# Attention over head pairs: query-half sums that cross the head border, fills and projections spread, and 64-row score matmuls widened to 128 rows over zeros

**Profile.** How to read it: one execution, slowest core, us unless ns; L and a number is a source line. 1 busy time by engine, 2 the same in 40 slices (tenths; PEclk the granted TensorE clock), 3 DMA queues, 4 the chain that set the end, 5 groups by cost and what they waited for, 6 DMA issues and landing times. The chain is left out here.

```text
span 785.1 us, 8287 instructions; the slowest of 8 cores (774.2 to 785.1 us)
## 1 busy us (share of the span) xinstructions
PE 631.7 (80%) x2610; PEld 459.6 (59%) x2610; DVE 572.6 (73%) x849; ACT 409.9 (52%) x731; POOL 440.8 (56%) x382
## 2 busy tenths in 40 slices
PE   4357688557959999985669899999999998998545
PEld 3237577436748878865555565666666565765322
DVE  4993866523999898983834869687778778786666
ACT  4566655346535343415534756565665757575322
POOL 0330755312695474502513988887887978788610
PEclk9757999776867878877876999999999999999859
DMA  9303224245763535224054323233232330300050
GB/s 260 108 8 118 74 56 130 74 127 169 240 206 92 176 124 153 79 75 114 1 104 75 89 59 77 67 79 73 68 78 73 73 78 21 86 27 17 0 221 27
DMA packets 33738, 74.15 MB, mean 94 GB/s; under 512 B 5744, under 2 KB 10992, under 8 KB 33184
## 3 DMA queue, kind: packets, MB, share of 16 engines
q1 hardware_dynamic: 33696, 73.63, 33.7%
HBM read 62.41 MB, written 4.92 MB: 86 GB/s over the span
## 5 line engine op out<-in xcount | busy, mean ns | idle before, releaser
L1746 DVE TENSOR_TENSOR_SCAN scan_state<-scan_da,scan_state 128x512 f32<-128x512 f32 x64 | 104.6, 1635 | 18.9 <-POOL scan_state L1564 12.3
L1564 POOL TENSOR_TENSOR scan_state<-scan_u,scan_rows_b 128x512 f32<-128x512 f32 x64 | 91.4, 1429 | 0.0
L1584 POOL TENSOR_TENSOR scan_state<-scan_state,scan_rows_c 128x256 f32<-128x256 f32 x64 | 54.5, 852 | 61.2 <-DVE scan_state L1746 61.2
L1586 POOL TENSOR_TENSOR scan_y<-scan_y,scan_state 128x256 f32<-128x256 f32 x64 | 69.1, 1080 | 5.0
L112 POOL TENSOR_TENSOR ffn_wgu<-down_raw,ffn_wgu 128x1024 fp32r<-128x1024 f32 x14 | 38.3, 2736 | 56.3 <-ACT ffn_wgu L960 56.3
L1728 DVE TENSOR_REDUCE pair_nmax<-pair_s 128x1 f32<-128x512 f32 x64 | 43.6, 681 | 35.0 <-PE pair_s L1846 35.0
L1896 PE MATMUL pair_o<-pair_pt,pair_v 128*128 128x512 f32 x128 | 57.7, 594 | 0.1
L1626 ACT ACTIVATE pair_probs<-pair_s,pair_nmax 128x512 f32<-128x512 f32 x64 | 44.0, 688 | 15.2 <-DVE pair_nmax L1728 15.2
L1622 ACT ACTIVATE scan_da<-scan_dt,scan_a_all 128x512 f32<-128x512 f32 x64 | 46.6, 730 | 1.1 <-DVE scan_state L1746 1.1
L1655 ACT COPY pair_pt<-pair_t 128x512 f32<-128x512 f32 x64 | 37.7, 588 | 12.0 <-PE pair_t L1873 12.0
L106 PE MATMUL pair_s<-pair_kn,pair_qn 128*128 128x512 f32 x64 | 32.7, 511 | 11.3 <-DVE pair_qn L1723 9.7
(11 more groups left out here) (364 smaller groups left out, 2037.3 us busy)
## 6 DMA issues: line engine op xcount, KB each, us to landing
down_raw<-in_ffn_w SPq DMA_DIRECT2D x24, 352.0 KB, 3.2
ternary_raw<-in_ffn_w SPq DMA_DIRECT2D x24, 352.0 KB, 4.4
down_raw<-in_ffn_w SPq DMA_DIRECT2D x16, 512.0 KB, 5.0
pair_raw_q<-in_pair_w SPq DMA_DIRECT2D x8, 576.0 KB, 3.8
wq_dram<-ternary_quant SPq DMA_DIRECT2D x24, 176.0 KB, 2.2
wq<-wq_dram SPq DMA_DIRECT2D x3, 1408.0 KB, 9.9
ffn_draw<-in_ffn_w SPq DMA_DIRECT2D x16, 256.0 KB, 4.2
pair_raw_o<-in_pair_w SPq DMA_DIRECT2D x8, 512.0 KB, 4.7
```

What stands on the lines that cost most here:

```text
L1564: pool.tensor_tensor(st[:, m % 3], g.u[:, ct], rows_b[:, n % NROW], ALU.mult).then_inc(s["dbu"], 1)
L1584: pool.tensor_tensor(own, own, rows_c[:, n % NROW], ALU.mult).then_inc(s["z"], 1)
L1586: pool.tensor_tensor(g.y[:, ct], g.y[:, ct], own, ALU.add).then_inc(s["y"], 1)
L1746: dve.tensor_tensor_scan(st[:, n % 3], da[:, n % 2], st[:, n % 3], 0.0, ALU.mult, ALU.add).then_inc(s["scan"], 1)
```

**Starting point.**

| | before |
|---|---|
| three runs, us | 782.34, 786.49, 801.95 (median 786.49) |
| profiled execution, us | 786.88 |
| its span, slowest core (core 3), us | 785.1 |
| granted TensorE clock, cores | 0.865 to 0.876 |
| PE / DVE / ACT / POOL busy over the span | 80% / 73% / 52% / 56% |
| first and last score matmul start, us | 412.0, 716.6 |

**Reference program.**

```python
q = (cq @ Wq_up.T + bq_up).reshape(B, T, H, DN + DR).transpose(0, 2, 1, 3)
q_full = jnp.concatenate([q_nope, _rope(q_rope)], axis=-1)
kvu = (c_kv @ Wkv_up.T + bkv_up).reshape(B, T, H, DN + DV).transpose(0, 2, 1, 3)
k_nope, v = (kvu[..., :DN], kvu[..., DN:])
k_full = jnp.concatenate([k_nope, jnp.broadcast_to(k_rope[:, None], (B, H, T, DR))], axis=-1)
scores = jnp.einsum('bhqd,bhkd->bhqk', q_full, k_full) / float(np.sqrt(DN + DR))
attn = jax.nn.softmax(scores, axis=-1)
out = jnp.einsum('bhqk,bhkd->bhqd', attn, v)
out = out.transpose(0, 2, 1, 3).reshape(B, T, H * DV) @ Wo.T
# beside it, per step of the scan:
state = state * dA + (d * u)[..., None] * b[:, None, :]
y = jnp.einsum('bdn,bn->bd', state, c)
```

**Patch.** The value sum of a head is done in two halves of 256 queries: the first behind the head's fourth quarter, the second in the first quarter of the next head. Its output copy and low part move there as well, and `pair_ot` gets a third slot. The projections of the pair before move from quarters 0 to 3 to quarters 1, 2, 4, 5 (their adds to 2, 3, 5, 6), and each fill of the next pair gets a quarter of its own; the two value fills go to the first quarter of their own pair, so that both heads' keys and queries come before them. The 64-row matmul becomes a 128-row one over all of `qr2` against `g.kr_of[u]`, whose other half is zero; it is written by one more ScalarE copy and two memsets ahead of the stage.

```diff
                 act.copy(g.kr[:], up[NCH][:]).then_inc(s["kr_hi"], 1)
-                act.copy(g.kr_below[DR:], up[NCH][DR:]).then_inc(s["kr_hi"], 1)
+                act.copy(g.kr_of[0][0:DR], up[NCH][0:DR]).then_inc(s["kr_hi"], 1)
+                act.copy(g.kr_of[1][DR:], up[NCH][DR:]).then_inc(s["kr_hi"], 1)
...
                     dve.wait_ge(s["kr"], 5 * t + 4)
                     dve.tensor_copy(kr[:, t, 1], kr[:, t, 0]).then_inc(s["kr"], 1)
+                dve.memset(g.kr_of[0][DR:].bitcast(F32), 0.0)
+                dve.memset(g.kr_of[1][0:DR].bitcast(F32), 0.0)
                 for k in range(KD // 2):
...
-        ot = sb("pair_ot", [P, 2, 2, NT], F32R)
+        ot = sb("pair_ot", [P, 3, 2, NT], F32R)
         nmax, psum_, prec = (sb(f"pair_{n}", [P, NP]) for n in ("nmax", "psum", "prec"))
...
-        split_at = {0: ("kv", 0), 1: ("q", 0), 3: ("q", 1), 4: ("q", 2)}
-        out_bank = (1, 1, 0, 1)
+        split_at = {1: ("q", 0), 2: ("kv", 0), 3: ("q", 1), 4: ("q", 2)}
+        project_at = {1: 0, 2: 1, 4: 2, 5: 3}
+        add_at = {2: 0, 3: 1, 5: 2, 6: 3}
+        out_bank = (1, 0, 1, 0)
         last_bank = gb + sc
-        FILLS = [("qr", 0, 0), ("kn", 0, 0), ("qn", 0, 0), ("kn", 1, 0), ("qn", 1, 0), ("v", 0, 0), ("v", 0, 1)]
-        NF = len(FILLS)
-        HI = [kind != "qr" for kind, _, _ in FILLS]
-        LO = [kind not in ("qr", "v") for kind, _, _ in FILLS]
-        NHI, NLO = sum(HI), sum(LO)
-        QN = [FILLS.index(("qn", u, 0)) for u in range(U)]
-        def side(u, q):
-            order = {1: 3, 3: 4} if u else {0: 0, 2: 1, 3: 2}
-            return [order[q]] if q in order else []
-        def behind(u):
-            return [5, 6] if u else []
+        def fills_of(r, at):
+            more = r + 1 < PAIRS
+            if at == 0:
+                return [("v", 0, r), ("v", 1, r)]
+            if at == 1 and r == 0:
+                return [("qr", 0, 1)]
+            if at in (2, 3, 5, 6) and more:
+                return [(("kn", "qn")[at in (3, 6)], at // NP, r + 1)]
+            if at == 7 and r + 2 < PAIRS:
+                return [("qr", 0, r + 2)]
+            return []
...
+        FIRST = [("qr", 0, 0), ("kn", 0, 0), ("qn", 0, 0), ("kn", 1, 0), ("qn", 1, 0)]
+        FILLS = FIRST + [f for r in range(PAIRS) for at in range(U * NP) for f in fills_of(r, at)]
+        SPLIT = [f for f in FILLS if f[0] != "qr"]
+        place = {f: n for n, f in enumerate(FILLS)}
+        split_place = {f: n for n, f in enumerate(SPLIT)}
+        low_place = {f: n for n, f in enumerate(f for f in SPLIT if f[0] != "v")}
...
-                                    rotary(r + 1)
-                                for f in side(u, q):
-                                    fill(r + 1, f)
+                            if q == 0 and r + u:
+                                output(*divmod(U * r + u - 1, U))
+                            if more_pairs and at == 2:
+                                rotary(r + 1)
+                            for f in fills_of(r, at):
+                                fill(f)
                             if r + 2 < PAIRS and at in split_at:
-                                act.wait_ge(s["f_ps"], NF * (r + 1))
+                                act.wait_ge(s["f_ps"], place["v", 1, r] + 1)
                                 pair_hi(act, g, split_at[at][0], r + 2, split_at[at][1])
...
+                def output(r, u):
+                    dve.wait_ge(s["ot_hi"], U * r + u + 1)
+                    dve.scalar_tensor_tensor(out=ot[:, slot(r, u), 1], in0=ob[0][:], scalar=bias(r, 5 + u),
+                                             in1=ot[:, slot(r, u), 0].bitcast(F32), op0=ALU.add, op1=ALU.subtract).then_inc(s["ot_lo"], 1)
...
+                                tok = add_at[at]
+                                add(r - 1, tok, ob[out_bank[tok]])
                             if more:
                                 scan(n)
                             if more and q:
                                 normalise(n + NP - 1, (u + 1) % U, q - 1)
+                            if q == 0 and r + u:
+                                output(*divmod(U * r + u - 1, U))
                             if more_pairs:
-                                if u == 0 and q == 1:
+                                if at == 1:
                                     rotate_a(r + 1)
                                     rotate_b(r + 1)
-                                if u == 0 and q == 2:
+                                if at == 2:
                                     rotate_lo(r + 1)
-                                for f in side(u, q):
-                                    fill(r + 1, f)
+                            for f in fills_of(r, at):
+                                fill(f)
                         if more:
                             normalise(NP * (U * r + u + 2) - 1, (u + 1) % U, NP - 1)
                         else:
...
             def _(pe):
-                def fill(r, f):
-                    kind, u, x = FILLS[f]
-                    if f < 2:
-                        if r:
-                            pe.wait_ge(s["f_hi"], NHI * r - 1 + f)
-                    elif FILLS[f - 2][0] == "qr":
-                        pe.wait_ge(s["qr_in"], r + 1)
-                    else:
-                        pe.wait_ge(s["f_lo"], NLO * r + sum(LO[:f - 2]) + 1)
-                    if f in (0, 1):
-                        piece = "kv" if f else "q"
-                        pe.wait_ge(s[f"{piece}_lo"], W1_CHUNKS[piece] * (r + 1))
-                    out = gb[(NF * r + f) % 2]
+                def fill(f):
+                    kind, u, r = f
+                    if place[f] >= 2:
+                        before = FILLS[place[f] - 2]
+                        if before[0] == "qr":
+                            pe.wait_ge(s["qr_in"], before[2] + 1)
+                        elif before[0] == "v":
+                            pe.wait_ge(s["f_hi"], split_place[before] + 1)
+                        else:
+                            pe.wait_ge(s["f_lo"], low_place[before] + 1)
...
                     pe.matmul(sc[q % 2][:], qr1[:, r % 2, u, cols], g.kr[:], start=False, stop=False)
-                    lanes = slice(u * DR, (u + 1) * DR)
-                    pe.matmul(sc[q % 2][:], qr2[lanes, r % 2, cols], (g.kr_below if u else g.kr)[lanes], start=False,
-                              stop=True).then_inc(s["s_ps"], 1)
+                    pe.matmul(sc[q % 2][:], qr2[:, r % 2, cols], g.kr_of[u][:], start=False, stop=True).then_inc(s["s_ps"], 1)
                 def project(r, tok, out, heads=range(U)):
...
                     for u in heads:
-                        last = mm3(pe, out[:], [ot[:, u, h, cols] for h in range(2)],
+                        last = mm3(pe, out[:], [ot[:, slot(r, u), h, cols] for h in range(2)],
                                    [W(r, h, OO + u * D, D) for h in range(2)], u == 0, u == U - 1)
                     if heads[-1] == U - 1:
                         last.then_inc(s["w_ps"], 1)
-                for f in range(NF):
-                    fill(0, f)
+                def weighted(r, u, half):
+                    h0 = U * r + u
+                    pe.wait_ge(s["pt_in"], NP * h0 + 2 * half + 2)
+                    if half == 0:
+                        pe.wait_ge(s["f_hi"], split_place["v", 1, r] + 1)
+                        if h0:
+                            pe.wait_ge(s["ot_lo"], h0)
+                        if r:
+                            pe.wait_ge(s["x_add"], NP * (r - 1) + (4 if u else 2))
+                    cols = slice(half * HALF, (half + 1) * HALF)
+                    for k in range(NP):
+                        done = pe.matmul(ob[0][:, cols], v[:, k, u * DV:(u + 1) * DV], pt[:, k, cols], start=k == 0, stop=k == NP - 1)
+                    if half:
+                        done.then_inc(s["o_ps"], 1)
...
                                 scores(r + (u + 1) // U, (u + 1) % U, q)
-                            if u == 0 and r:
-                                used = NP * (r - 1) + (0, 1, 0, 2)[q]
-                                if used:
-                                    pe.wait_ge(s["x_add"], used)
-                                project(r - 1, q, ob[out_bank[q]])
-                            if u and not more_pairs:
-                                project(r, q, last_bank[q], [0])
-                            if more_pairs:
-                                for f in side(u, q):
-                                    fill(r + 1, f)
-                        pe.wait_ge(s["pt_in"], NP * (U * r + u) + NP)
-                        pe.wait_ge(s["f_hi"], NHI * (r + 1))
-                        if U * r + u:
-                            pe.wait_ge(s["ot_lo"], U * r + u)
-                        if u == 0 and r:
-                            pe.wait_ge(s["x_add"], NP * (r - 1) + 3)
-                        for k in range(NP):
```

(133 more changed lines are left out.)

4 lines of the change are left out of this document (1 added, 3 removed).

**Forecast.** The prediction took TensorE to bound the kernel from 412 to 740 us. It summed 24 + 14 - 3 = 35 us, took off 3 us for new collisions, and expected 32 us gained: 754.5 us, between 742 and 768.

**Outcome.** The kernel now needs 0.62% less time.

| | before | after |
|---|---|---|
| median of 20 runs each on the same chips, us | 782.27 | 779.31 |
| ratio, with its 95% interval | | 0.9938 (0.9921 to 0.9955) |
| profiled execution / its span, us | 786.88 / 785.1 | 779.83 / 778.0 |
| PE / DVE / ACT / POOL busy over the span | 80 / 73 / 52 / 56% | 77 / 74 / 53 / 55% |
| one pair in mid stage, us | 40.90 | 40.94 |

The kernel is 0.6% faster, where 4% was forecast (754.5 us against the 786.49 us known then). The last line of the table is the distance between the output copies of one pair's first head and the next's, over three pairs of the profiled cores. It did not move.

What follows compares the result with a forecast made beforehand.

Steps and rivals of the forecast that it cites:

- TensorE bounds the stage, so what it saves is gained: From 412 to 740 us TensorE bounds the kernel: busy 37.11 of 40 us, against GpSimd 32.93 and VectorE 31.48.
- A 128-row matmul in place of the 64-row one saves 0.38 us, 24 us in all, all of it on the path: In the scores, a full-row matmul saves 0.38 us, 64 times: 24 us on TensorE's path, as zero rows add no columns.
- Waits of 3 us a pair for the low part of the queries shrink to a third: TensorE's waits before scores (11.3 us) and value fills (9.5 us), 3 us a pair: a third kept, 14 us gained.
- Halving the value sums costs 3 us in all: In the value sums, halving moves columns and adds four short starts a pair: about 3 us in all against the gain.
- 3 us for new collisions: In a pair of 36.5 us, GpSimd's 33.7 and VectorE's 32.3 us are tied by the scan: 3 us taken off.
- The way to the slower side: VectorE's queue becomes the bound: TensorE waits 3 us at each of 15 head borders, 45 us, near 795 us; slower 0.03.

**Why the forecast missed.**

A pair of heads in mid stage adds up, on the slowest core of each profiled execution, as TensorE's work at full clock + its waits + what the low clock costs. The work is what is left over from the other columns; it has in it the 0.1 to 0.2 us that each wait adds at its ends. All times in us. "Full rows" are the 64-row score matmuls made 128 rows over zeros; "GpSimd narrowed" has its product and sum behind each scan step on 32 of 256 columns, "rotation narrowed" VectorE's rotary operations on 64 of 512; in the last line nine matmuls of the next pair's queries are done twice, 2.1 us ahead of the wait. Of these three the lines show a pair in which the clock held.

| kernel | pair | waits | low clock | work |
|---|---|---|---|---|
| before | 40.9 | 2.9 | 0 | 38.0 |
| before with full rows alone, full-clock pair | 40.2 | 4.9 | 0 | 35.3 |
| after | 40.9 | 3.5 | 2.9 | 34.5 |
| after, GpSimd narrowed | 37.2 | 2.3 | 0 | 34.9 |
| after, rotation narrowed | 37.5 | 2.6 | 0 | 34.9 |
| after, one fill twice (+2.1) | 38.5 | 1.4 | 0 | 37.1 |

**The main cause** of the small gain: the change took 3.5 us a pair from TensorE's work, and lost them again as 0.6 us more waiting and 2.9 us at the low clock behind one long wait. TensorE waits there for VectorE, whose work between the second quarter's row maximum and the low part of the next pair's queries goes on without a gap, with the rotation of the next pair inside it. The re-timing made this worse: in the same three quarters TensorE had 15.0 us of work before (551.29 to 566.24) and has 10.9 after (8.8 up to the half sum, 2.1 for it and the transposes), as one of three projections, half a value sum and the narrow matmuls left them, while VectorE's run went only from 16.6 us, 0.9 of them a wait for TensorE, to 14.7. The wait at its end grew from 1.5 to 3.5 us, and at that length the clock went with it in most pairs. At full clock TensorE would have reached the next pair's scores at 557.7, before their queries at 558.0, so some 0.4 of the 2.9 us would have been waiting in any case. That the low clock is a cost of its own, and not another name for the wait, the doubled matmuls show: with 2.1 us more of TensorE work ahead of the wait in seven pairs the granted clock of the eight cores was 0.986 for 0.941 (477 to 677 us), and the kernel took less time, 0.982 of the kernel before for 0.994.

**Point by point.**

- *TensorE bounds the stage, so what it saves is gained.* This is the step that failed. It was read from 37.11 of 40 us busy, and that is an average over the eight query quarters of a pair: TensorE set the pace in five of them and VectorE in three. Work removed in the three becomes waiting.
- *A 128-row matmul in place of the 64-row one saves 0.38 us, 24 us in all, all of it on the path.* The size is close: the starts moved from 0.31, 0.42 and 0.34 us apart to 0.23, and the work of a pair fell by 2.7 us with the full rows alone (38.0 to 35.3), 0.34 a score. "All of it on the path" was wrong. Alone, the full rows gave 0.35%, about 3 us, with an interval that reaches no change: TensorE's waits grew from 2.9 to 4.9 us a pair, and some pairs lost 1.6 us to the clock. The Trainium skill, TensorEngine Tiling (Array Packing), section Key Properties, says that a change of tiling mode drains TensorE; the 0.31 and 0.34 us on either side of the 64-row matmul agree.
- *Waits of 3 us a pair for the low part of the queries shrink to a third.* They were not cut at all. The two short waits (1.5 and 1.4 us) became one of 3.5. The forecast did name the mechanism, VectorE's queue ahead of the next queries, but counted it as what remains of an old wait. It should have counted TensorE's and VectorE's work between the same two hand-overs, in the new order.
- *Halving the value sums costs 3 us in all.* No row stood behind this term, and no such cost shows: one half takes 1.73 us and the other 1.54 at full clock, with 0.19 us more at the start of the projection behind it; a whole took 3.43.
- *3 us for new collisions.* This term was far too small: seven pairs with 0.6 us of added wait and 2.9 us at the low clock are about 24 us. The clock was not in the sum, as it stood at 1.00 in the stretch that was read, where the waits were at most 1.5 us. That was one core: on five others of the same profile it stood at 0.96 in some stretches of 40 us, 11 of 40 in all, each time behind the same wait of 1.5 us. The sign that the clock hung on these waits was there to be read.
- *The way to the slower side*, VectorE's queue as the bound with 3 us of waiting at every head border and an end near 795 us, came true in kind at one border in two, with 3.5 us there. It was given 0.03, and half of it was enough to take the gain away.

**What the two parts are worth.** In ratio to the kernel before, full rows alone came to 0.9965 (0.9927 to 1.0002), everything but the full rows to 1.0028 (1.0001 to 1.0056), both to 0.9938 (0.9921 to 0.9955). Taken singly, the first is not clear of no change, and the second only just. Moving the waited-for add one quarter ahead in the full change gave 0.9835, and the wait went on to the next score matmul (2.9 to 3.5 us): the order of one add is worth 1%, and doesn't shorten VectorE's run.

**GpSimd's share.** With GpSimd's product and sum behind each scan step on 32 of 256 columns, VectorE's scan step fell from 1.57 to 1.33 us, the long wait from 3.5 to 2.0 us, and the pair from 40.9 to 37.2 where the clock held. With VectorE's own rotation on an eighth of its columns the four operations still took 3.86 us where the whole took 4.58, and the pair fell to 37.5, with 0.9 us less waiting and, on the slowest core, the clock at full. The Trainium skill, SBUF — State Buffer, section Who interferes with whom, states that a VectorE instruction with two SBUF inputs contends with a GpSimd instruction that reads SBUF, and that `tensor_reduce` does not; the row maximum, 0.67 to 0.69 us in every mid-stage row read here, and the scan agree. What is left of the wait with no GpSimd at all wasn't tried; its larger product ahead of the scan was whole in every run.

**What to carry to other kernels.**

Before counting a saving on an engine that is 93% busy, cut the loop at its hand-overs (the places where one engine waits for the other) and compare both engines' work between each two of them: a saving counts only where that engine arrives last. When spreading work over a loop, leave it, or put it, where the other engine's longest run lies; and count a wait that grows past what the profile has shown so far at up to twice its length, as the clock may go with it (here 3.5 us brought 2.9 more). Read the granted clock of all cores, not of one. Where an operation hardly shrinks with its columns, as VectorE's rotation did here, narrow the neighbour to learn what that costs.

**What the runs showed of the hardware.**

- The clock behind a wait of TensorE in mid stage, all cores of the eight profiles, 470 to 690 us. Waits of 1.2 to 1.5 us, mostly 1.4: no fall in 75. The wait of 1.5 us in the kernel before: a fall behind 11 of 40. 1.9 to 2.05 us: 31 of 84. 2.8 to 3.3 us: 29 of 42. 3.3 to 3.6 us: 35 of 41, and in the changed kernel the granted clock was 0.93 or less in 27 of 40 stretches of 40 us. A fall in the kernel before, core 7:

```profile
522.68 0.50 PE L106 MATMUL pair_s<-pair_kn,pair_qn 128*128 128x512 f32 x1 [1.55 <-DVE pair_qn L1723]
...
524.31 1.11 PE L1873 MATMUL pair_t<-ident,pair_probs 128*128 128x128 f32 x4
```

  The four transposes take 1.11 us where they take 0.60 elsewhere. The Trainium skill, TensorE: Matmul & The Clock Gate, section What's actually happening, says that the gate follows how busy the engine has recently been; the fall behind the longest wait agrees. What decides between two equal waits, of 1.5 us or of 2, stays open.
- VectorE's four rotary operations on 64 columns took 1.20, 0.77, 0.71 and 1.18 us beside GpSimd's; the same on 512 took 0.67, 1.22, 1.05 and 1.64.
- In the profiled execution of the changed kernel with the 64-row matmuls put back, 9 us above that kernel's median, the slowest core had a granted clock of 0.79 and 0.81 from 637 to 677 and from 677 to 717 us, with TensorE busy for 38.2 and 40.0 us of them, and starts 0.26 us apart where they are 0.23 elsewhere. Two cores of one die showed it. Nothing here says why.
